# Weight loads that wait for two gathers, and position rows added as they are needed

### Which function is being tuned?

```python
x = tok_emb[tokens] + pos_emb[jnp.arange(tokens.shape[1])][None]
for l in range(L):
    x = _layer(x, W_in[l], conv_w[l], conv_b[l], W_B[l], W_C[l], D_vec[l], W_out[l], ln_g[l], ln_b[l])
...
def _layer(x, W_in_l, cw, cb, WB, WC, Dv, Wo, g, b):
    xp = x @ W_in_l.T                    # 256 -> 2 * 512
    x_in, x_gate = jnp.split(xp, 2, axis=-1)
    # depthwise causal convolution of 4 taps over time, plus cb
    u = _silu(...)
    Bu = u @ WB.T                        # 512 -> 64
    # scan over time: h = 0.95 * h + 0.05 * Bu
    y = hs @ WC.T + Dv * u
    y = y * _silu(x_gate)
    z = y @ Wo.T + x
    # layer norm of z
```

### What was edited?

SyncE waits for the first two gathers before it issues pieces "g", "b", "c" and "o" of layer 0. VectorE adds the positions of pair 0 before it makes the low part of "x"; it adds those of pair 1 after the low part of pair 0, and those of pairs 2 and 3 after the first and the second half of the first step's taps. TensorE turns only pair 1 before the first gate half, and pairs 2 and 3 after the first and the second gate half; ScalarE copies them after the first and the second gate half too.

```diff
 (SyncE)
                 load("x", 0)
                 sp.dma_start(pos[:], t["pos_emb"][0:T, :]).then_inc(pos_loaded, 16)
                 sp.dma_start(par[:], t["params"]).then_inc(par_loaded, 16)
+                for j in range(TS):
+                    sp.wait_ge(gathered[j], 16)
                 for w in "gbc":
                     load(w, 0)
                 load("o", 0)
 (ScalarE, layer_body)
                     silu(0)
-                    if i == 0:
-                        for g in range(2, G):
-                            take_embedded(g)
                     silu(1)
                     gates(0)
+                    if i == 0:
+                        take_embedded(2)
                     if alive(i - 1):
                         y_high_part(i - 1, 0)
                     gates(1)
+                    if i == 0:
+                        take_embedded(3)
                     weights_high(i)
 (VectorE)
+                def add_pos(j):
+
+                    dve.wait_ge(gathered[j], 16)
+                    dve.wait_ge(pos_loaded, 16)
+                    nc.vector.tensor_tensor(emb[:, j, :], emb[:, j, :], pos[:], ALU.add).then_inc(pos_added, 1)
...
                     tap(2, 0), tap(2, 1), tap(3, 0), tap(3, 1)
+                    if i == 0:
+                        add_pos(4), add_pos(5)
                     tap(1, 2), tap(1, 3), tap(2, 2), tap(2, 3), tap(3, 2), tap(3, 3)
+                    if i == 0:
+                        add_pos(6), add_pos(7)
...
+                add_pos(0), add_pos(1)
                 low_part("x", 0)
-                for j in range(SEQS):
-                    dve.wait_ge(gathered[j], 16)
-                    dve.wait_ge(pos_loaded, 16)
-                    nc.vector.tensor_tensor(emb[:, j, :], emb[:, j, :], pos[:], ALU.add).then_inc(pos_added, 1)
-                    if j == 1:
-
-                        dve.wait_ge(x_high, 1)
-                        nc.vector.tensor_tensor(xl[0][:], x_res[:, :, tokens(0)], xh[0][:].bitcast(F32), ALU.subtract
-                                                ).then_inc(x_low, 1)
+                dve.wait_ge(x_high, 1)
+                nc.vector.tensor_tensor(xl[0][:], x_res[:, :, tokens(0)], xh[0][:].bitcast(F32), ALU.subtract).then_inc(x_low, 1)
+                add_pos(2), add_pos(3)
                 low_part("g", 0)
 (TensorE, layer_body)
                     x_half(1)
                     if i == 0:
-                        for g in range(1, G):
-                            embedded(g)
+                        embedded(1)
...
                     gate_half(0)
+                    if i == 0:
+                        embedded(2)
...
                     gate_half(1)
+                    if i == 0:
+                        embedded(3)
```

### Where does the old version spend its time?

One profiled execution on the slowest core, in us unless ns is written; L12 is line 12 of the kernel. 1 busy time (PEld: TensorE's weight loads), 2 busy tenths in 40 slices (PEclk: granted clock), 3 DMA queues, 4 the chain that ended last, 5 costly groups with the idle time before them and its releaser, 6 DMA issues.

```text
span 353.8 us, 9743 instructions; the slowest of 8 cores (347.5 to 353.8 us)
## 1 busy us (share of the span) xinstructions
PE 307.8 (87%) x3728; PEld 282.2 (80%) x3728; DVE 300.8 (85%) x694; ACT 231.6 (65%) x459; POOL 215.4 (61%) x197
## 2 busy tenths in 40 slices
PE   0188799999999999999999599889997998699954
PEld 0087799999999999999999498668785786489832
DVE  2195899999999999999999976988798899987784
ACT  2188769888898888988887725777455555433521
POOL 7313788787996879968889857874151451540220
PEclk9999899999999999999999969999999999969985
DMA  5923422001211022100000000000000000000001
GB/s 134 262 85 79 102 62 68 30 10 61 61 59 35 16 59 61 32 8 25 30 2 3 0 0 2 3 3 3 2 4 17 17 6 0 17 4 19 4 16 44
DMA packets 8109, 12.74 MB, mean 36 GB/s; under 512 B 1536, under 2 KB 4224, under 8 KB 8064
## 3 DMA queue, kind: packets, MB, share of 16 engines
q1 hardware_dynamic: 7680, 11.08, 11.4%
q0 software_dynamic: 384, 1.05, 1.0%
HBM read 11.07 MB, written 1.05 MB: 34 GB/s over the span
## 4 chain that ended last, share of the span: by engine, by line
PE 64%; DVE 16%; issue 9%; ACT 5%; DMA 3%; POOL 1%; DVEq 0%; ACTq 0%; POOLq 0%
PE bank L1166 24%; PE bank L1225 13%; PE bank L1182 3%; DMA emb<-in_tok_emb,idx 3%; PE bank L1469 3%; PE bank L1362 2%; DVE lmax L975 2%; PE bank L1380 2%; PE bank L1200 2%; PE bank L1198 2%; PE bank L1213 2%; DVE nmx L1000 2%; PE bank L1280 2%; DVE u_all L895 2%; PE bank L1432 2%
## 5 line engine op out<-in xcount | busy, mean ns | idle before, releaser
L895 DVE SCALAR_TENSOR_TENSOR u_all<-bank,par,u_all 128x254 f32<-128x254 f32 (+2 forms) x192 | 77.0, 465 | 4.6 <-ACT u_all L576 4.5
L1166 PE MATMUL bank<-xh,win_h 128*128 128x256 f32 x288 | 60.1, 291 | 1.4 <-ACT xh L529 1.4
L1166 PE MATMUL bank<-xh,win_l 128*128 128x256 f32 x288 | 57.8, 283 | 0.0
L1166 PE MATMUL bank<-xl,win_h 128*128 128x256 f32 x288 | 57.6, 282 | 0.0
L1166 PEld LDWEIGHTS bank<-xh,win_h 128*128 128x128 f32 x288 | 44.8, 193 | 2.6 <-issue 2.1
L404 POOL TENSOR_TENSOR ul_all<-u_all,uh_all 128x512 fp32r<-128x512 f32 x32 | 41.8, 1306 | 8.1 <-ACT u_all L595 8.1
L1166 PEld LDWEIGHTS bank<-xh,win_l 128*128 128x128 f32 x288 | 45.1, 193 | 0.0
L1166 PEld LDWEIGHTS bank<-xl,win_h 128*128 128x128 f32 x288 | 44.7, 192 | 0.0
L410 POOL TENSOR_TENSOR yl<-u_all,yh 128x512 fp32r<-128x512 f32 x32 | 40.9, 1291 | 5.4 <-ACT yh L537 5.4
L1225 PE MATMUL bank<-wo_h,yh 128*128 128x256 f32 x128 | 37.1, 290 | 0.0
L1225 PE MATMUL bank<-wo_l,yh 128*128 128x256 f32 x128 | 36.7, 286 | 0.0
(11 more groups left out here) (176 smaller groups left out, 853.2 us busy)
## 6 DMA issues: line engine op xcount, KB each, us to landing
win_raw<-in_win SPq DMA_DIRECT2D x8, 512.0 KB, 4.3
wo_raw<-in_wo SPq DMA_DIRECT2D x4, 512.0 KB, 4.4
wc_raw<-in_wc SPq DMA_DIRECT2D x8, 128.0 KB, 2.6
out<-zn SPq DMA_DIRECT2D x8, 128.0 KB, 1.7
wb_raw<-in_wb SPq DMA_DIRECT2D x4, 128.0 KB, 3.9
win_raw<-in_wqk SPq DMA_DIRECT2D x1, 512.0 KB, 3.9
win_raw<-in_wv SPq DMA_DIRECT2D x1, 256.0 KB, 4.6
wc_raw<-in_wf SPq DMA_DIRECT2D x1, 256.0 KB, 2.7
```

The source lines that it names most:

```text
L895: nc.vector.scalar_tensor_tensor(dst[:, :, n:T], src[:, :, 0:T - n], par[:, k_par, 4 * m + 3 - n:4 * m + 4 - n], dst[:, :, n:T], ALU.mult, ...
L1166: last = nc.tensor.matmul(outp, l(k), r(k), start=(n == 0), stop=(n == 3 * chunks - 1))
```

### How long did it take before?

| | |
|---|---|
| median of 3 runs | 355.15 us |
| time of the profiled execution | 355.74 us |
| its span, slowest core | 353.8 us (cores 347.5 to 353.8) |
| PE busy | 307.8 us, 87% |
| DVE busy | 300.8 us, 85% |
| ACT busy | 231.6 us, 65% |
| POOL busy | 215.4 us, 61% |

### What was predicted before the run?

The prediction took loads, not TensorE, to bound the first 18 us. Most of the second gather's 6 us was not kept: first tap 3.6 us earlier, second SiLU some 3 us; 355.15 - 3.0 = 352.2 us, range 350.0 to 355.2 us.

### Faster or slower?

The kernel now needs 0.57% more time.

The changed kernel takes 1.0057 times the time of the kernel before (95% interval 1.0033 to 1.0082, 22 runs of each), which is 2.0 us more at 355.5 us. Its profiled execution took 356.59 us, with cores of 347.3 to 354.6 us (before 355.74 us, cores 347.5 to 353.8 us). The forecast was 352.2 us.

A forecast was written before the change was run, and what follows sets the result against it.

The forecast's parts named there:

- the gathers: Start of the kernel: with g, b, c and o held back, second gather at 9 us, 6 us earlier; first sums near 11.6 us.
- gathers that stay slow whatever runs beside them: Rival at the token gathers: 8 to 10 us each regardless, first tap at 23.3 us, kernel about 357.5 us; no chance given.
- the landing of the weights: Ahead of the first tap: g issued at 9 us lands near 14.5 us; after 2.8 us of splits, tap at about 17.4 us.
- the baseline: ScalarE's first tap before the change, taken as 20.96 us, so that a tap at about 17.4 us comes 3.6 us earlier.
- the moved adds and copies: VectorE's position adds around the first step's taps: two leave the stretch before (0.7 us), four enter, 0.9 us between the halves.
- what is lost in step 0 is carried to the end: From the second SiLU on: engines hand work over as before, so a gain of 3.0 us is carried to the end.
- the sign in step 0: First step: a gain was claimed, first tap 3.6 us earlier and second SiLU, before at 28.69 us, some 3 us earlier.

### Why was the prediction wrong?

**The main cause.** The kernel became 2.0 us slower (ratio 1.0057) because the held back weight loads arrive later than the first step can use them. The marks here are starts in the mean of the eight cores, from one traced execution of a kernel (two where two numbers stand); the first tap is ScalarE's first instruction of a step's convolution. With SyncE's wait as the only edit, the first tap of step 1 starts at 31.4 us in the mean of the cores, with the full change at 31.7 us, in the kernel before at 29.3 us. With the full change without the wait it starts at 29.2 and 29.6 us; with only the 512 KB of piece g (the gate half of W_in) taken out of the wait, at 29.4 us. Of the 2.4 us of the full change, 1.3 us are there at the first tap of step 0, and 1.1 us come between it and step 1.

**Right: the gathers.** The prediction put the second gather at 9 us and TensorE's first sums at 11.6 us. The position add of the second gather came at 9.1 us and the sums at 11.8 us, means of the eight cores (before: 13.4 and 16.0 us). Its rival, gathers that stay slow whatever runs beside them, is refuted by the same numbers.

**Wrong: the landing of the weights.** The prediction had g land at about 14.5 us, b and c without a further wait, and the first tap at 17.4 us. ScalarE's split of g, the making of its high part, starts at 16.0 us and its second instruction on c at 19.8 us, both means; the first tap starts at 20.3 us, 2.9 us later than forecast and 1.3 us later than before (19.0 us). Of the 2.9 us, 1.5 us are the landing of g, and 1.4 us come behind it, where the prediction had no wait and ScalarE waits for b and c (1.17 and 0.93 us on the slowest core). Two things were wrong in the estimate:

- The weights' queue runs dry, and only a part of what it would have moved is made up by the gathers. From 8 to 11 us, core 2 of the kernel before moved this (packets, MB, share of 16 engines):

```profile
q1 hardware_dynamic: 311, 0.55, 64.9%
q0 software_dynamic: 74, 0.21, 31.6%
```

and the same core of the changed kernel this:

```profile
q0 software_dynamic: 210, 0.57, 69.0%
q1 hardware_dynamic: 63, 0.03, 3.7%
```

The gathers' queue (q0) moves 0.36 MB more, but the weights' queue (q1) moves 0.03 instead of 0.55 MB. In the mean of the cores both together move 0.44 instead of 0.81 MB from 8 to 11 us, and 0.55 instead of 0.82 MB from 11 to 14 us. Although g is issued at 9.52 us on this core, its data come mainly after 11 us. The Trainium skill, DMA: Bandwidth & Descriptors, section Anatomy of one DMA, states a fixed cost of about 2 us for a transfer issued by GpSimd, besides its bytes. These loads are issued by SyncE; there the trace has 1.6 us from the issue to the landing of the 4 KB of token indices on the same core. That the pause before the data of g is a cost of this kind, hidden in the kernel before by the loads ahead, was not tested.

- The duration of a load was too short. The prediction took 5 to 6 us for a 512 KB load; the row of the kernel before from which it took them has 6.3 us, the median of five loads. In the changed kernel it is 7 us from the second gather's add to the split of g, in the mean. All cores now issue this load within 1 us of each other, beside gathers, and from 11 to 14 us four of them (0, 2, 5, 6) get 0.30 to 0.34 MB on the weights' queue and the other four 0.61 to 0.71 MB. Piece c stands behind g and beside o and the next layer's x; with those two held until c had landed, c was split 1.8 us earlier, of which about 1 us is left when that execution's earlier gathers are taken off.

**Wrong: the baseline.** The forecast took 20.96 us as the time of the first tap before. That was core 7, on which the second gather's add came at 15.3 us; the mean over the cores was 13.4 us, and the mean first tap 19.0 us. So a first tap at 17.4 us would have been a gain of 1.6 us in the mean, not 3.6 us; how much of it the slowest core's time would have kept, no run shows. In the changed kernel four of eight cores start step 1 later than the slowest one did before: at 33.2, 33.1, 33.3 and 32.8 us (cores 0, 2, 5 and 6) against 31.1 us.

**Wrong in part: the moved adds and copies.** The prediction charged 0.9 us for the two adds between the tap halves, and nothing for two copies that ScalarE now makes behind the second SiLU: it had the engines hand work to each other as before from there on. In the changed kernel the two adds took 1.64 or 1.65 us on all eight cores, since one of them ran beside GpSimd's subtraction. The stretch from the first tap to the second SiLU stayed at 7.4 us even so, as VectorE no longer comes late to its taps. From the second SiLU to the first tap of step 1 it grew from 2.9 to 4.0 us. This is the 1.1 us between the two first taps.

With the order as the only edit the two adds took 0.75 or 0.76 us on every core: there GpSimd's subtraction began after the first of them had begun, in the changed kernel 0.2 us ahead of it. The stretch from the first tap to the second SiLU was then 6.9 and 6.6 us, 0.5 and 0.8 us shorter than before. That gain is missing in the changed kernel, where the collision takes 0.9 us. The whole stretch to step 1 was 10.8 and 10.5 us, against 10.3 us before and 11.4 us in the full change. So the moves nearly give back what they cost when the loads come as before, and a cost of 0.2 to 0.5 us is left that the marks do not exclude. Moving the two adds ahead of the taps gained nothing in time that shows (1.0068 of before, interval 1.0042 to 1.0094): the adds of pair 3 then met GpSimd and left TensorE idle, and on seven of eight cores step 1 waited 0.66 to 1.02 us for TensorE, which ran at a lower clock for a part of its sums.

**Right: what is lost in step 0 is carried to the end.** The difference is 2.4 us at the first tap of step 1 and 2.0 us at the states of the last step. The forecast carried a gain in the same way; it was the sign in step 0 that was wrong.

What stays open: why the restarted loads run at half the rate on four of the cores. The runs show it but do not separate the eight cores' reading of the same piece from the gathers beside it. It is also open how much of the slower landing of g is the pause of the queue and how much the lower rate behind it. The kernels with one part of the change have no ratio of their own; the split between the parts rests on marks of one or two traced executions each.

### What carries over to other kernels?

Holding back a later load to speed up an earlier one pays only if the queue does not run dry in between: count what it would have moved while it stands idle (here 0.55 MB in 3 us, of which the gathers took up 0.2 to 0.4 MB), add the restart, and ask when the held load is needed, not only when the early one lands. If bytes must be held back, hold the ones needed last; here holding g as well cost about 2 us against holding only b, c and o, by the marks of one execution each. And take a baseline from all cores: the slowest core of one execution can owe its lateness to the very thing that the change speeds up.

### What did the runs show of the hardware?

A VectorE add of two SBUF tensors, 0.42 us by itself, took 1.31 us beside a GpSimd subtraction. In the changed kernel, core 2, the tile `emb` (duration ns min/median/max) and GpSimd in the same window:

```profile
L841 DVE TENSOR_TENSOR emb<-emb,pos x8: 410/418/1310, 9.1 to 29.2; 128x256 f32<-128x256 f32 x8
```

```profile
24.71 1.26 POOL L400 TENSOR_TENSOR xl<-x_res,xh 128x512 fp32r<-128x512 f32 x1 [11.08 <-ACT xh L531]
```

On the same core of the kernel before the longest of the eight adds took 0.43 us; none of them ran beside a subtraction of GpSimd. The Trainium skill, SBUF — State Buffer, section SBUF: two separate sides, says that VectorE's second pair of SBUF ports is shared with GpSimd as an exclusive lock for a whole instruction, also for a VectorE instruction with two SBUF inputs against a GpSimd instruction that reads SBUF. The trace agrees: the first of the two adds began at 24.95 us, when the subtraction was running, and ended at 26.26 us, 0.29 us after the subtraction (25.97 us); the second took 0.41 us.

A hole in TensorE's work also cost clock. Core 2 of the changed kernel, busy us by engine and granted clock (PEclk) by stretch:

```profile
15.00:20.00 5.00, 2.89 (x23) 2.65 (x23) 1.22 (x1) 1.47 (x2) 0.00 (x0) 1.00 0.90 227
20.00:26.00 6.00, 0.91 (x8) 0.71 (x7) 3.38 (x7) 5.48 (x10) 1.26 (x1) 0.97 0.68 214
26.00:32.00 6.00, 5.60 (x27) 5.63 (x28) 4.61 (x12) 4.06 (x9) 2.89 (x2) 0.50 0.09 24
```

TensorE was idle for 5.5 us ahead of 26.4 us, because it waited for the position adds of pair 2 ahead of the second gate half. From 26 to 32 us the granted clock was 0.50, the lower of the two levels (1.2 GHz), and a group of two matmuls took 0.63 instead of 0.39 us. From 24 to 32 us the clock was 0.53 to 0.81 on the eight cores of the changed kernel; in the kernel before it was 1.00 on cores 1 to 7 and 0.79 on core 0. It explains little of the 2.0 us: from the second SiLU to the first tap of step 1 five cores take 3.91 or 3.92 us, as in the kernel with the order alone (3.90 to 3.92 us, at a clock of 1.00), and three take 4.00 to 4.17 us, so at most 0.3 us are left for the clock. In the kernel with the adds of pair 2 moved ahead of the taps the same kind of hole came just ahead of step 1, and there it cost more: 3.9 us on the core whose clock was 1.00 from 30 to 34 us, and 4.7 us on a core with 0.69, although their sums began within 0.4 us of each other.
